# Spreading the reciprocals of an attention block over its steps

## The edit

On VectorE the four reciprocals stand at steps 1, 3, 6 and 8 of the next block where they stood at 1, 2, 4 and 5; the two products at 4 and 9 where they stood at 3 and 6; the residuals at 13 and 18 where they stood at 10 and 16. On TensorE the projections stand at steps 11 and 16 where they stood at 8 and 14. The denominators stay at step 0. The number of instructions and what each computes stay the same.

```diff
@@ VectorE, loop over the steps
                 if rb and m == 0:
                     denominators(rb - 1)
-                if rb and m in (1, 2, 4, 5):
-                    half = (m - 1) % 3
-                    inverted(rb - 1, m // 4, half)
-                if rb and m in (3, 6):
-                    divided(rb - 1, m // 6)
-                if rb and m in (10, 16):
-                    residual(2 * (rb - 1) + (m == 16))
+                if rb and m in (1, 3, 6, 8):
+                    inverted(rb - 1, m // 5, m in (3, 8))
+                if rb and m in (4, 9):
+                    divided(rb - 1, m // 9)
+                if rb and m in (13, 18):
+                    residual(2 * (rb - 1) + (m == 18))
@@ TensorE, loop over the steps
-                if rb and m in (8, 14):
-                    projected(2 * (rb - 1) + (m == 14))
+                if rb and m in (11, 16):
+                    projected(2 * (rb - 1) + (m == 16))
```

## The program it belongs to

```python
q = (x @ Wq + bq).reshape(n, H, DK)
k = (x @ Wk + bk).reshape(n, H, DK)
v = (x @ Wv + bv).reshape(n, H, DK)
logits = jnp.einsum('ehd,ehd->eh', q[rows] * scale, k[cols]) + att_bias
row_max = jax.ops.segment_max(logits, rows, num_segments=n)
p = jnp.exp(logits - row_max[rows])
denom = jax.ops.segment_sum(p, rows, num_segments=n)
att = p / denom[rows]
y = jax.ops.segment_sum(att[:, :, None] * v[cols], rows, num_segments=n)
out = y.reshape(n, H * DK) @ Wo + bo
...
x = _layernorm(x + out)
```

## The kernel as it stood

| | |
|---|---|
| median of 3 runs | 1287.15 us (1283.82 to 1288.16) |
| the profiled execution, time | 1289.35 us |
| its span | 1287.6 us |
| TensorE matmuls busy | 1214.6 us (94%) |
| VectorE busy | 862.7 us (67%) |
| ScalarE busy | 419.6 us (33%) |
| `weigh`, 100 times | 134.6 us and 63.6 us, about 1.99 us each |
| TensorE idle before `weighted` (all 1600 matmuls) | 5.0 us, most of it released by `weigh` |

### Profiler output for the unedited kernel

The page is one execution under the profiler, slowest core; times in us unless marked ns, Lnnn a source line. Parts: engine busy times, 40 slices in busy tenths (PEclk is TensorE's granted clock), DMA queues, the critical chain, the costliest instruction groups (busy, mean ns, idle before and its releaser), DMA issues.

```text
span 1287.6 us, 22149 instructions
## 1 busy us (share of the span) xinstructions
PE 1214.6 (94%) x8447; PEld 549.6 (43%) x8448; DVE 862.7 (67%) x1178; ACT 419.6 (33%) x564; POOL 306.5 (24%) x220
## 2 busy tenths in 40 slices
PE   6988888999898999999999999999999999999997
PEld 2333333333343334444444454453333555555553
DVE  7576665534434565562478873758999787978787
ACT  2445555522133122212301002154442343433432
POOL 2011010000010234354555555555461000000000
PEclk9989999999998999999999999999999999999999
DMA  8568886598698888734122212122323655556452
GB/s 307 217 220 264 283 290 186 191 395 314 217 371 294 292 287 271 257 76 131 14 38 34 50 20 49 2 24 32 43 32 100 221 206 197 169 182 207 154 181 103
DMA packets 64411, 222.77 MB, mean 173 GB/s; under 512 B 31224, under 2 KB 36088, under 8 KB 48358
## 3 DMA queue, kind: packets, MB, share of 16 engines
q1 hardware_dynamic: 34792, 156.40, 35.5%
q0 software_dynamic: 25184, 53.10, 16.5%
q10 hardware_dynamic: 4350, 12.07, 2.7%
HBM read 198.94 MB, written 59.94 MB: 201 GB/s over the span
## 4 chain that ended last, share of the span: by engine, by line
PE 72%; DVE 10%; issue 8%; DMA 7%; ACT 2%; DVEq 1%; SPq 1%; ACTq 1%
PE PS L1738 23%; PE PS L1687 10%; PE PS L1617 8%; PE PS L1983 5%; PE PS L1970 5%; PE PS L1553 4%; DVE R L1123 4%; PE PS L2016 3%; PE PS L1571 3%; PE PS L2003 2%; PE PS L1852 2%; PE PS L1607 2%; DMA W<-w_d 2%; DVE R L1158 1%; DMA w_d<-W 1%
## 5 line engine op out<-in xcount | busy, mean ns | idle before, releaser
L764 POOL DMA_INDIRECT bias_d<-R x160 | 268.8, 1680 | 333.1 <-DMA bias_d<-R 221.4
L1738 PE MATMUL PS<-R 128*128 128x512 f16 x1300 | 298.1, 381 | 0.0
L1738 PEld LDWEIGHTS PS<-R 128*128 128x128 f16 x1300 | 120.4, 98 | 180.7 <-issue 49.7
L1617 PE MATMUL PS<-R,XX 125*128 125x512 f16 (+2 forms) x612 | 130.9, 347 | 24.9 <-DVE R L878 16.1
L1518 ACT ACTIVATE R<-PS 128x1024 f32<-128x1024 f32 (+1 forms) x100 | 100.5, 1005 | 163.7 <-PE PS L1970 163.6
L1158 DVE SCALAR_TENSOR_TENSOR R<-R,W 128x1024 f32<-128x1024 f32 (+1 forms) x68 | 134.6, 1990 | 14.4 <-ACT R L1518 13.0
L1687 PE MATMUL PS<-W,XX 128*128 128x512 f16 x600 | 134.4, 383 | 4.8 <-DVE R L961 2.7
L878 DVE TENSOR_SCALAR R<-W,R 125x1250 f16<-125x1250 f16 x160 | 89.5, 606 | 46.9 <-PE PS L1617 43.3
L1123 DVE CUSTOM_DVE_ANT_0 R<-PS,R 128x1250 f16<-128x1250 f32 x80 | 116.8, 1459 | 5.5 <-PE PS L1906 2.9
L1983 PE MATMUL PS<-R 128*32 128x256 f32 (+1 forms) x1600 | 105.7, 382 | 5.0 <-DVE R L1158 4.2
L1970 PE MATMUL PS<-R 128*128 128x256 f16 (+3 forms) x800 | 106.0, 274 | 1.3 <-DVE R L1123 1.1
(11 more groups left out here) (220 smaller groups left out, 1357.0 us busy)
## 6 DMA issues: line engine op xcount, KB each, us to landing
bias_d<-bias_d POOLq DMA_DIRECT2D x39, 1280.0 KB, 10.7
R<-in_basis_s SPq DMA_DIRECT2D x32, 1024.0 KB, 6.8
W<-in_basis_s SPq DMA_DIRECT2D x28, 1024.0 KB, 6.6
W<-bias_d SPq DMA_DIRECT2D x27, 1024.0 KB, 4.9
R<-bias_d SPq DMA_DIRECT2D x13, 1024.0 KB, 4.8
R<-key_d SPq DMA_DIRECT2D x20, 500.0 KB, 3.7
R<-R SPq DMA_DIRECT2D x120, 80.0 KB, 6.3
W<-bias_d SPq DMA_DIRECT2D x7, 904.0 KB, 4.6
```

Source lines behind the costliest of these rows:

```text
L764: pool.indirect_dma_start(bias_d, bass.IndirectOffsetOnAxis(ap=idx[:, c:c + 1], axis=0), attr[:, c, :], None, bounds_check=DUMP + GC * P - ...
L1617: ins = T.matmul(mm_out(3 * (j % 2) + b, p1 - p0), own[0:EC, bass.ds(c, 1), :, :].rearrange("p c m w -> p (c m w)"), hots(p0, p1), start=f ...
L1738: ins = T.matmul(mm_out(SUM_BANK(s, i), D), lhs, rhs, start=n == 0, stop=n == len(terms) - 1)
```

## Timing with the edit

About level: a run takes 0.3% less time than it did.

| | before | after |
|---|---|---|
| median of 22 runs | 1287.39 us (1283.82 to 1292.13) | 1284.16 us (1280.82 to 1287.25) |
| ratio, 95% interval | | 0.997 (0.996 to 0.9981) |
| span of the profiled execution | 1287.6 us | 1284.2 us |
| first `denominators` start to the end of the span | 238.37 us | 234.62 us |

The last line leaves out what lies ahead of the change. There the same code took 1049.23 us in one profile and 1049.58 us in the other, so the stretch in which the change acts became 3.75 us shorter while the span lost 3.4 us.

The account below looks back on a forecast made before the run. The prediction took TensorE as the bound in the attention loop, made late by VectorE's extras at block heads. From 1287.15 us it took 3.8 for stalls and added 0.3 at the end: 1283.7 us, range 1281.2 to 1286.6.

Parts of the forecast that it names:

- What bounds: Loop of 100 attention steps: TensorE sets the pace, 2.43 us a step; a VectorE step with a reciprocal lasts 2.74 us.
- The gain, 3.6 to 3.8 us for four blocks: Block heads: TensorE loses 0.77 us over four steps and an estimated 0.13 after, 0.9 us a block; nearly all goes.
- That it is the spreading that gains: Steps 2, 5 and 7 without extras each give back about 0.38 us; later projections and residuals stay hidden, neither gets cheaper.
- The reserve that never runs out: Block head after the change: the reserve goes 0.29, 0.65, 0.33, 0.29, 0.65, 0.33, 0.7, 0.35, 0.3 us, never zero.
- The loss at the end, 0.3 us: Loop's end: last residual and denominators directly before the last product take 6.4 to 6.5 us instead of 6.17, about 0.3 later.
- The way to slower: Last block: projection at step 16 and residual at 18 collide with the tail, bias loads late; 1289 us, chance slower 0.04.

## Looking back

### Why the prediction was right

The main cause of the outcome: in the kernel before, VectorE's four reciprocals and two products with y, its extras beside the biases of every step, stood in six steps in a row. A VectorE step with a reciprocal took 2.72 to 2.84 us against TensorE's 2.43 us. That used up the reserve, the time by which a product with the biases is ready before TensorE wants it, and TensorE waited 0.9 us at the head of each block, 1.16 us in the block of 226 queries, 3.9 us in all. With steps free of extras in between it waits no more: the block's period fell from 57.17 to 56.26 us. The median went from 1287.39 to 1284.16 us, ratio 0.997 (0.996 to 0.9981).

- **What bounds.** The forecast took TensorE as the bound and VectorE as the one that makes it late at the head of a block. Measured: VectorE's busy time hardly changed (862.7 and 861.9 us); what changed are the times at which TensorE starts. The Trainium skill, Perfetto Trace Analysis, Optimization Strategy, says to look for the gaps of the contended engine within the stretch and for what releases them. The trace agrees: over the whole span TensorE is 94% busy in both kernels, and at the heads of the blocks of the kernel before the difference shows in gaps of 0.2 us before the sums and of 0.3 to 0.5 us before their weight loads, which stand at 0.2 us where nothing is late.
- **The gain, 3.6 to 3.8 us for four blocks.** It was read from one block (0.77 us over four steps and some 0.13 behind) and carried to the others. Measured: 3.90 us. The three wide blocks, 0.9 us forecast, gave 0.91 or 0.92; the fourth, with 226 query columns, gave 1.16, a little more than was allowed for it. Its head in the kernel before:

```profile
1221.16 1.83 DVE L1158 SCALAR_TENSOR_TENSOR R<-R,W 128x904 f32<-128x904 f32 x1
...
1223.49 0.97 PE L1983 MATMUL PS<-R 128*32 128x226 f32 x16
...
1223.77 1.76 DVE L1158 SCALAR_TENSOR_TENSOR R<-R 128x904 f32<-128x904 f32 x1
...
1226.28 1.73 DVE L1158 SCALAR_TENSOR_TENSOR R<-R 128x904 f32<-128x904 f32 x1
```

  VectorE's steps with a reciprocal take 2.61 and 2.51 us there, 0.23 less than the first two of a wide block (2.84 and 2.74), but TensorE's is 0.25 shorter (2.18 for 2.43). And the first product leaves a reserve of 0.50 us (1222.99 to 1223.49) where it leaves 0.61 in a wide block (1109.09 to 1109.70). The smaller reserve and 0.02 to 0.04 us in each of six steps make up the 0.25 us roughly; no run takes them apart.
- **That it is the spreading that gains.** The forecast gave the later projections and residuals no gain. Moved alone, they left the kernel at 1288.13 us against 1287.79 us for the kernel before beside it, and its period at 57.17 us. With reciprocals of one column instead of 128, all at their old places, the period was 56.26 us. One free step instead of three gave a period of 56.76 us; two reciprocals to a step gave 58.12 us, and 1291.83 us for the kernel. The stall follows the crowding both ways.
- **The reserve that never runs out.** The forecast counted 0.29 us left after the first reciprocal and then between 0.29 and 0.7. Measured, product's end to TensorE's start: about 0.3, then 0.75, 0.43, 0.29, 0.74, 0.41, 0.85, 0.53 and 0.38 us. The low of 0.29 us was met, but partly by luck: the free steps gave 0.44 to 0.46 us where 0.38 was forecast, since a product directly behind another starts 1.90 to 1.97 us after it and not 2.05, and a step with a product with y took 0.14 or 0.15 us where some 0.04 was forecast.
- **The loss at the end, 0.3 us.** Right in mechanism, mis-sized: the term measured 0.14 us (6.17 us before; 1.95 and two steps of 2.18 after). The forecast added 1.65 us for the residual with its statistics, 0.4 us for the denominators behind it, and latencies. Measured, the denominators start 1.55 us after the residual, 0.08 us before its statistics end, and the last product starts 0.40 us after them. The kernel with projections and residuals moved alone shows the same 1.95 us, so the loss belongs to that half of the change.
- **The sum.** 1283.7 us was forecast and 1284.16 measured. The forecast's net gain was 3.5 us; the traces show 3.75 us in the stretch that changed, and the medians 3.2 us. That the two times lie within 0.5 us of each other is in part luck, as runs of one kernel lie over 6 us apart (1280.82 to 1287.25 us). The way to slower that it named, a collision at the end and late bias loads to 1289 us, did not come: no stall beyond the 0.14 us is left to account for.

### What to carry to other kernels

An engine that is 67% busy can still hold the bound one up, if its side work stands in a row: compare, step by step, its duration with the bound engine's pace and add up the excess against the reserve. Then leave as many free steps between the extras as pay the excess back before the reserve is out. Here three free steps took the whole stall away and one took about half (0.91 to 0.50 us); two were not tried. Measure such a thing by the period between two marks in the trace, since the times of whole runs here scatter by more than the effect.

### What the hardware showed beside this

- Directly behind one another, VectorE's operations overlap a little. In the changed kernel a product starts 0.07 us before its forerunner's end (1123.29), 1.90 us after its start:

```profile
1121.32 1.97 DVE L1158 SCALAR_TENSOR_TENSOR R<-R 128x1024 f32<-128x1024 f32 x1
...
1123.22 2.06 DVE L1158 SCALAR_TENSOR_TENSOR R<-R,W 128x1024 f32<-128x1024 f32 x1
```

- The Trainium skill, VectorE: DVE Perf Modes, The DRAIN you can't avoid, has a flush behind each operation, but lets a next one that is not held start earlier. The trace agrees with the latter, by these rows, and so does the kernel with two reciprocals to a step, where two in a row took 1.76 us and not two times 0.95.
- A late product costs TensorE its lateness and hardly more. In the kernel with two reciprocals to a step, products ended at 1111.28 and 1114.78 us and TensorE's sums began at 1111.33 and 1114.84, 0.05 and 0.06 us later.
